# Softmax factors for two steps at once, later joins and transposes, and V copied by ScalarE in the first attention

### What does this kernel compute?

```python
dots = jnp.einsum('bhqd,bhkd->bhqk', q, k)          # 16 maps of 512 x 512 a batch
attn_w = jax.nn.softmax(dots, axis=-1)
lam = jnp.exp(jnp.sum(lambda_q1 * lambda_k1)) - jnp.exp(jnp.sum(lambda_q2 * lambda_k2)) + LAMBDA_INIT
attn_w = attn_w.reshape(B, H, 2, T, T)
attn_w = attn_w[:, :, 0] - lam * attn_w[:, :, 1]
attn = jnp.einsum('bhqk,bhkd->bhqd', attn_w, v)
...
```

### Which lines change?

The reciprocal and the factor are formed once for two steps, on two columns, in the odd step. The join of step n is done one step later in VectorE's list. The transposes, and with them the copies, the products and the output, come four steps behind instead of three; the transposes of an even step of the count now share a step with a product, and the projections, which keep their places (step 4 of a group for q and k, step 0 for V), now share one too. The copies of V for the later batches move from VectorE to ScalarE; those of the first batch were there before. The paths for GpSimd joins and VectorE copies, which were never taken, go.

```diff
-    LEAD, TURN = 2, 3
+    LEAD, TURN = 2, 4
...
             def turn(n):
-                if A.on_dve(n):
-                    pe.wait_ge(joined_dve, n + 1 - A.by_pool(n))
-                else:
-                    pe.wait_ge(joined_pool, A.by_pool(n))
+                pe.wait_ge(joined, n + 1)
                 if n:
-                    taken(n - 1)
+                    pe.wait_ge(taken, n)
...
+            def take_v(use):
+                b, half = use[1:]
+                act.wait_ge(projected, A.count[use])
+                if b >= 2:
+
+                    act.wait_ge(pv_done, 16 * (b - 1))
+                nc.scalar.activation(M.V0[b % 2][:, 2 * half:2 * half + 2, :], PS[:, A.bank(use):A.bank(use) + 2, :], ACT.Copy)\
+                  .then_inc(v_out, 1)
...
                 use = A.extra.get(n - 1)
-                if use is not None and use[0] == "qk":
-                    high(use)
+                if use is not None:
+                    if use[0] == "qk":
+                        high(use)
+                    else:
+                        take_v(use)
...
             def ratio(n):
 
                 g, b, hp, j, qt = A.tile(n)
+                pair = slice(n % 8 - 1, n % 8 + 1)
                 dve.wait_ge(exp_done, n + 1)
-                nc.vector.reciprocal(M.s2[:, n % 8:n % 8 + 1], M.s2[:, n % 8:n % 8 + 1]).then_inc(inverse, 1)
-                dve.wait_ge(inverse, n + 1)
-                nc.vector.scalar_tensor_tensor(out=M.cc[:, n % 8:n % 8 + 1], in0=M.s1[:, b, qt, 32 * hp + j:32 * hp + j + 1],
-                                               scalar=M.nlam[:, 0:1], in1=M.s2[:, n % 8:n % 8 + 1],
+                nc.vector.reciprocal(M.s2[:, pair], M.s2[:, pair]).then_inc(inverse, 1)
+                dve.wait_ge(inverse, n // 2 + 1)
+                nc.vector.scalar_tensor_tensor(out=M.cc[:, pair], in0=M.s1[:, b, qt - 1:qt + 1, 32 * hp + j],
+                                               scalar=M.nlam[:, 0:1], in1=M.s2[:, pair],
                                                op0=ALU.mult, op1=ALU.mult).then_inc(factor, 1)
...
-            for n in range(N + A.TURN + 1):
-                m = n - A.TURN
-                if 0 <= m < N and not A.on_act(m):
-                    take(m)
-                if n < N:
+            for n in range(N + 1):
+                if n < N and n % 2:
                     ratio(n)
-                    if A.on_dve(n):
-                        join(n)
+                if n:
+                    join(n - 1)
                 if n + A.LEAD < N:
                     maxima(n + A.LEAD)
                 use = A.extra.get(n - 1)
-                if use is not None:
-                    if use[0] == "qk":
-                        low(use)
-                    else:
-                        take_v(use)
+                if use is not None and use[0] == "qk":
+                    low(use)
```

More of the change, by code:

```diff
@@ L109, in output @@
         return k // 8 if k >= 0 and k % 8 == 0 and k // 8 < self.G else None
[L111 to L123, removed]
 def attention0(nc, M):
@@ L146, in attention0 @@
         v_out = sem("v_out")
-        v_first = sem("v_first")
         bounced = [sem(f"bounced{i}") for i in range(2)]
@@ L155, in attention0 @@
         factor = sem("factor")
-        scaled = sem("scaled")
-        joined_pool = sem("joined_pool")
-        joined_dve = sem("joined_dve")
+        joined = sem("joined")
         turned = sem("turned")
-        taken_act = sem("taken_act")
-        taken_dve = sem("taken_dve")
+        taken = sem("taken")
         pv_done = sem("pv_done")
@@ L211, in _ @@
             nc.gpsimd.memset(M.s1[:], 1.0).then_inc(s_set, 1)
-            for n in range(N):
-                if A.on_dve(n):
[L214 to L220, removed]
         @block.tensor
@@ L230, in slot @@
                         pe.wait_ge(lo_done, last[1] + 1)
-                    elif last[1] == 0:
-                        pe.wait_ge(v_first, last[2] + 1)
                     else:
-                        pe.wait_ge(v_out, 2 * (last[1] - 1) + last[2] + 1)
+                        pe.wait_ge(v_out, 2 * last[1] + last[2] + 1)
                 return A.bank(use)
@@ L265, in scores @@
                 mm.then_inc(scored, 1)
-            def taken(n):
-                if A.on_act(n):
-                    pe.wait_ge(taken_act, n + 1)
-                else:
-                    pe.wait_ge(taken_dve, n // 2 + 1)
             def turn(n):
-                if A.on_dve(n):
-                    pe.wait_ge(joined_dve, n + 1 - A.by_pool(n))
-                else:
-                    pe.wait_ge(joined_pool, A.by_pool(n))
+                pe.wait_ge(joined, n + 1)
                 if n:
-                    taken(n - 1)
+                    pe.wait_ge(taken, n)
                 for kt in range(4):
@@ L286, in product @@
                 if kt == 0:
-                    taken(8 * g + 7)
+                    pe.wait_ge(taken, 8 * g + 8)
                     if g:
                         pe.wait_ge(o_out, g)
[L291 to L294, removed]
+                    if hp == 0:
+                        pe.wait_ge(v_out, 2 * b + 2)
                 for j in range(2):
@@ L343, in take @@
                 nc.scalar.activation(turned_tile(n), PS[:, 6, :].rearrange("p (k q) -> p k q", q=P), ACT.Copy)\
-                  .then_inc(taken_act, 1)
+                  .then_inc(taken, 1)
+            def take_v(use):
[5 more added lines that the diff above has]
+                  .then_inc(v_out, 1)
             act.dma_start(M.Wqk[:, 0:1], M.Wqk_dram[:, 0:1]).then_inc(w_first, 16)
@@ L350, in _ @@
                 else:
-                    act.wait_ge(projected, A.count[use])
-                    nc.scalar.activation(M.V0[0][:, 2 * use[2]:2 * use[2] + 2, :], PS[:, A.bank(use):A.bank(use) + 2, :],
-                                         ACT.Copy).then_inc(v_first, 1)
+                    take_v(use)
             act.wait_ge(own, 2)
@@ L359, in _ @@
                 m = n - A.TURN
-                if 0 <= m < N and A.on_act(m):
+                if 0 <= m < N:
                     take(m)
                 use = A.extra.get(n - 1)
-                if use is not None and use[0] == "qk":
-                    high(use)
+                if use is not None:
+                    if use[0] == "qk":
+                        high(use)
+                    else:
+                        take_v(use)
                 g = A.output(n)
@@ L389, in ratio @@
                 g, b, hp, j, qt = A.tile(n)
+                pair = slice(n % 8 - 1, n % 8 + 1)
                 dve.wait_ge(exp_done, n + 1)
-                nc.vector.reciprocal(M.s2[:, n % 8:n % 8 + 1], M.s2[:, n % 8:n % 8 + 1]).then_inc(inverse, 1)
-                dve.wait_ge(inverse, n + 1)
-                nc.vector.scalar_tensor_tensor(out=M.cc[:, n % 8:n % 8 + 1], in0=M.s1[:, b, qt, 32 * hp + j:32 * hp + j + 1],
-                                               scalar=M.nlam[:, 0:1], in1=M.s2[:, n % 8:n % 8 + 1],
+                nc.vector.reciprocal(M.s2[:, pair], M.s2[:, pair]).then_inc(inverse, 1)
+                dve.wait_ge(inverse, n // 2 + 1)
+                nc.vector.scalar_tensor_tensor(out=M.cc[:, pair], in0=M.s1[:, b, qt - 1:qt + 1, 32 * hp + j],
+                                               scalar=M.nlam[:, 0:1], in1=M.s2[:, pair],
                                                op0=ALU.mult, op1=ALU.mult).then_inc(factor, 1)
[L397 to L411, removed]
             def join(n):
-                dve.wait_ge(factor, n + 1)
+                dve.wait_ge(factor, n // 2 + 1)
                 a, c = (M.Pr[:, (2 * n + i) % PRING, :] for i in range(2))
                 nc.vector.scalar_tensor_tensor(out=a, in0=c, scalar=M.cc[:, n % 8:n % 8 + 1], in1=a,
-                                               op0=ALU.mult, op1=ALU.add).then_inc(joined_dve, 1)
+                                               op0=ALU.mult, op1=ALU.add).then_inc(joined, 1)
             link = Links(dve, own)
```

### What did one profiled run look like?

The page is one execution under the profiler, slowest core; times in us unless marked ns, Lnnn a source line. Parts: engine busy times, 40 slices in busy tenths (PEclk is TensorE's granted clock), DMA queues, the critical chain, the costliest instruction groups (busy, mean ns, idle before and its releaser), DMA issues. The chain is left out here.

```text
span 1075.8 us, 15040 instructions
## 1 busy us (share of the span) xinstructions
PE 778.1 (72%) x4848; PEld 358.2 (33%) x4848; DVE 808.7 (75%) x1474; ACT 690.8 (64%) x1427; POOL 215.3 (20%) x227
## 2 busy tenths in 40 slices
PE   5787787787766897123024489999987399989996
PEld 2333333333332333000012112222216267656765
DVE  3999999999994742875977578799915657766776
ACT  3888888888985465221002158788862199869985
POOL 0000000000000000193002512412000056546654
PEclk8699999999999898656556569999978599999999
DMA  6123222132211500520000310120000000000000
GB/s 190 59 84 93 59 89 88 60 111 66 72 46 45 148 0 1 182 74 0 0 1 0 100 38 31 40 70 1 2 1 0 1 2 3 11 12 4 2 12 11
DMA packets 37996, 48.62 MB, mean 45 GB/s; under 512 B 4917, under 2 KB 29749, under 8 KB 37881
## 3 DMA queue, kind: packets, MB, share of 16 engines
q1 hardware_dynamic: 37768, 47.46, 14.4%
q10 hardware_dynamic: 144, 0.13, 0.0%
HBM read 30.74 MB, written 17.83 MB: 45 GB/s over the span
## 5 line engine op out<-in xcount | busy, mean ns | idle before, releaser
L775 DVE TENSOR_REDUCE neg_max<-PS 128x2 f32<-128x1024 f32 x128 | 149.9, 1220 | 30.6 <-PE PS L636 30.0
L1571 POOL CAST o<-o 128x512 f16<-128x512 f32 x144 | 120.7, 838 | 214.1 <-ACT o L1562 211.5
L727 ACT ACTIVATE exp_ring<-PS 128x512 f32<-128x512 f32 x256 | 133.7, 606 | 43.4 <-PE PS L666 43.4
L384 DVE TENSOR_REDUCE neg_max<-PS 128x2 f32<-128x1024 f32 x128 | 155.8, 1218 | 7.3 <-PE PS L263 7.3
L1631 DVE TENSOR_TENSOR o<-o 128x512 f16<-128x512 f32 x144 | 102.1, 718 | 56.8 <-POOL o L1571 35.8
L281 PE MATMUL PS<-ident,exp_ring 128*128 128x128 f32 x512 | 83.1, 286 | 46.8 <-ACT turned L343 46.0
L1523 PE MATMUL PS<-w_high,o 128*128 128x128 f16 x576 | 104.0, 219 | 7.0 <-DVE o L1631 7.0
L333 ACT ACTIVATE exp_ring<-PS,neg_max 128x512 f32<-128x512 f32 x128 | 88.7, 693 | 31.4 <-DVE neg_max L384 31.0
L1526 PE MATMUL PS<-w_high,o 128*128 128x128 f16 x576 | 103.8, 219 | 0.0
L1525 PE MATMUL PS<-w_low,o 128*128 128x128 f16 x576 | 103.8, 219 | 0.0
L281 PEld LDWEIGHTS PS<-ident,exp_ring 128*128 128x128 f32 x512 | 57.2, 144 | 130.4 <-DVE exp_ring L416 66.8
(11 more groups left out here) (212 smaller groups left out, 1492.6 us busy)
## 6 DMA issues: line engine op xcount, KB each, us to landing
q_scratch<-qk_parts SPq DMA_DIRECT2D x60, 128.0 KB, 1.8
k_scratch<-qk_parts SPq DMA_DIRECT2D x60, 128.0 KB, 1.8
q_stack<-q_scratch SPq DMA_DIRECT2D x17, 384.0 KB, 3.8
k_stack<-k_scratch SPq DMA_DIRECT2D x17, 384.0 KB, 4.6
qk_parts<-in_piwT SPq DMA_DIRECT2D x1, 2048.0 KB
w_stage<-in_fcT SPq DMA_DIRECT2D x8, 256.0 KB, 10.2
w_stage<-in_prT SPq DMA_DIRECT2D x8, 256.0 KB, 2.8
q_stack<-q_scratch SPq DMA_DIRECT2D x3, 512.0 KB, 3.5
```

The source lines that it names most:

```text
L384: nc.vector.tensor_reduce(M.nm0[:, n % 4, :], PS[:, bank:bank + 2, :], AX.X, ALU.max, negate=True)\
L727: nc.scalar.activation(M.Pr[:, n % RING, :], PS[:, 4 + n % 3, :], ACT.Exp, scale=A.scale).then_inc(exp_done, 1)
L775: nc.vector.tensor_reduce(cols, PS[:, bank:bank + 2, :], AX.X, ALU.max, negate=True).then_inc(freed, 1)
L1571: nc.gpsimd.tensor_copy(M.hh[n % Q][:], M.sq[n % Q][:]).then_inc(hi_done, 1)
```

### How long did it take before?

| what | value |
|---|---|
| time, median of 3 runs | 1083.55 us (1082.88 to 1084.37) |
| profiled execution | 1077.63 us, span 1075.8 us |
| VectorE busy over the span | 808.7 us (75%) |
| TensorE matmuls busy | 778.1 us (72%) |
| ScalarE busy | 690.8 us (64%) |

### What did the forecast say?

VectorE bounds the first attention, but ScalarE passes only 0.7 us a group, 11 us, about 15 with overlap, less 1.5 us longer drain: 1070 us predicted, range 1056 to 1081, chance of faster 0.83.

### What happened to the run time?

Change in run time: +1.3%.

| | kernel before | changed kernel |
|---|---|---|
| time, median of 4 runs each | 1083.22 us (1082.73 to 1084.37) | 1096.15 us (1093.17 to 1104.43) |
| profiled execution | 1077.63 us, span 1075.8 us | 1096.25 us, span 1094.4 us |

The ratio is 1.013, with a 95% interval of 1.0075 to 1.0186. Ratios here compare undisturbed runs alone and are not quotients of the medians shown. The last output copy of the first attention begins at 342.22 us in the profile of before and at 355.45 us in that of after: 13.2 us lie there, about as much as the medians differ. The profiled execution of before is a short one (1077.63 us) and is 5.4 us shorter behind that point too, where nothing was changed; why is open.

The account below looks back on a forecast made before the run.

Parts of the forecast that it names:

- VectorE was the limit: First attention: VectorE busy 38.87 of 40 us, TensorE clock granted in full, ScalarE busy 33.18 of 40.
- 35 us as the most that VectorE could give: First attention: pairing reciprocal to join saves 1.76 us a group, moved V copies 0.45; 35 us in 16 groups.
- the waits behind the projections: Product and projection in one step delay the next transposes: ScalarE waits 0.6 us a group, as much again for V projections.
- old waits: ScalarE's existing wait for the product that frees the transposed buffer, 0.93 us a group, was to stay.
- how much of ScalarE's idle time is gain: Of ScalarE's 3.3 us idle a group, 0.7 us was to become gain after deductions, 11 us in all.
- 0.45 for the V copies: V copies moved to ScalarE were to take at most 0.45 us a group of its idle time.
- the overlap: ScalarE instructions running back to back overlap, adding a few us and raising the gain from 11 to about 15 us.
- The other side: Product and projection in one step hold up scores and transposes; waits 4 us a group, about 1092 us; slower given 0.09.

### Why was the prediction wrong?

**Main cause.** With transposes, copies, products and output four steps behind, while the projections kept their places, each projection came to stand behind a product in the same TensorE step, and ScalarE's output copy came right behind its high copy (its copy of the projected q and k). TensorE then waited up to 2.02 us with nothing to do for the exponentials that free its next bank, its granted clock fell to half for some microseconds, twelve times between 60 and 325 us, and it ran late behind these places. In the kernel before the longest such wait was 0.9 us, as its waits from 60 to 320 us show:

```profile
PE PS L263 <- ACT exp_ring L335: 10.2, 12, 0.9
```

Multiplying zeros in that wait, with nothing moved, kept the clock at 1.00 and took the kernel from 1096.15 to 1081.81 us: the low clock costs 14.3 us. The other 18.4 us of the fourth step are waits and a longer drain at full clock: with three steps and the rest of the change kept, the kernel took 1063.46 us. So 1083.42 - 20.0 (factors in pairs, later joins, V copies on ScalarE) + 18.4 (crowded steps) + 14.3 (clock) = 1096.1 us. These parts are differences from one run to the next, so that they add up proves nothing. The ends of the first attention in the profiles (342.22 us before, 324.87 with three steps, 340.07 with zeros, 355.45 changed) give 17.4, 15.2 and 15.4 us for the same three.

**Right: VectorE was the limit, and the rest of the change takes time off.** The prediction put 35 us as the most that VectorE could give and said that ScalarE would let through only a part of it. With three steps the gain is 20.0 us. Over four groups in a row, two of them with a V projection, VectorE was busy 97% and ScalarE 85% before (73.27 to 151.93 us), and with three steps they are almost equally full, 93% and 92% (70.80 to 145.04 us).

**Right in sum: the waits behind the projections, at full clock.** The prediction put 0.6 us of new waits a group behind the projections of q and k and as much again on average behind those of V, 1.2 us a group. A group without a V projection takes 18.33 us with the clock held by zeros and 17.92 with three steps, one with a V projection 21.17 and 19.20: 0.41 and 1.97 us more, 1.19 us on average. That the size came out is in part luck, for the estimate charged ScalarE alone. The scores come late too: behind a V projection in the changed kernel TensorE stood 1.53 us before it could begin the scores, and VectorE then idled 1.64 us before its maxima. ScalarE's own idle time before the copies of the transposes, 2.1 us a group by the prediction (0.93 of old waits and 1.2 of new ones), was 2.5 us with the clock held (35.0 us in 110 steps) and 3.8 us in the changed kernel (48.7 us in 102 steps).

**Wrong in size: how much of ScalarE's idle time is gain.** The first step that failed was to take ScalarE's idle time, 3.3 us a group, less 0.45 for the V copies and 0.93 for an old wait, as gain: 1.9 us a group before the new waits, some 31 us, and about 35 with the overlap. With three steps, where the new waits are absent, the kernel gained 20.0 us, and four groups in a row went from 78.66 to 74.24 us, 1.1 us a group. Two terms were mis-sized. The 3.3 us was read from 220 to 260 us, a stretch that lies mostly in groups with a V projection (210.60 to 250.82 us); from 60 to 325 us ScalarE was idle 38.9 us in 109 steps, 2.9 us a group, and the two groups below, the second with a V projection, had 2.45 and 3.15 us in the kernel before:

```profile
112.84:131.94 19.10, 14.45 (x69) 6.13 (x68) 18.53 (x34) 16.65 (x44) 0.00 (x0) 1.00 0.29 84
131.94:151.93 19.99, 16.55 (x73) 6.72 (x72) 19.42 (x35) 16.84 (x44) 0.00 (x0) 1.00 0.26 80
```

And of this not 0.93 but 1.57 us a group stay idle with three steps (17.92 - 16.53 and 19.20 - 17.45 us). From 60 to 325 us ScalarE waits there not only for the products that free its buffer (10.9 us) but for the transposes (6.8 us) and the row maxima (6.3 us). So at full clock the gain of the other parts and the new waits cancel: 1081.81 us with zeros, no different from the kernel before, where the prediction said 1070. That is 11.8 us of its miss of 26.1.

**Missing: the clock, put at nothing.** The second step that failed, and the larger, 14.3 us of the miss: the prediction noted that the clock was granted in full and then costed every TensorE row at that clock. It did not ask whether the new order leaves TensorE without work for longer at a stretch than the old one. The fourth step put alone into the kernel before shows how much hung on this: 1097.79 us, 14.4 us slower, while a group with a V projection took 20.25 us where the clock stayed at 1.00, as before (19.99 and 20.23), and 22.81 us at a mean of 0.85. The rows carry the two levels: four transposes took 0.63 us at a granted 1.00 (2.4 GHz) and 1.11 us at 0.50 (1.2 GHz), and scores 0.60 and 1.06. The Trainium skill, "TensorE: Matmul & The Clock Gate", Part 1, says the same of the two levels, and that it is activity which releases the throttle. Here matmuls with a tile of zeros were enough to keep it released. The Trainium skill prices, in the section "HAM oscillation" of the same page, the loss at half of the throttled time; from the mean clock of 0.92 over 265 us that is an estimate of 2 x 0.08 x 265 x 0.5 = 21 us. The runs measured less, 14.3 us; that part of the slow time lies in waits for ScalarE anyway is a likely reason, but not one that a run shows.

**The other side came true, by another sum.** The prediction named a slower end of about 1092 us, by product and projection holding up the scores as well as the transposes and waits of 4 us a group. The place was right and so, nearly, was the time, but the time by luck: those waits alone end at 1081.81 us, no different from the kernel before; only the clock makes the change slower.

**The V copies were not the cause.** With the copies back on VectorE and four steps kept, the median was 1095.16 us, no run was below 1079.69 us, and TensorE's 2.0 us wait was still there. What their place is worth by itself is not settled.

### What carries over to other kernels?

When a stage is shifted against another on an in-order engine, list what each step then holds: here one number, four steps behind instead of three, brought two long TensorE pieces into one step and two ScalarE copies side by side, and cost 32.7 us, more than the 20.0 us that the rest of the change brought. Look for the longest stretches in which TensorE has nothing to do, not only at the sum of its waits, and read the granted clock in short windows: groups with the same work took 21.17 or 23.93 us by the clock alone. If a long wait can't be avoided, put work that is due anyway into it; with the product issued ahead of the waiting scores the kernel took 1073.27 us, 22.9 us less than the changed one. And take an engine's idle time from whole periods, here four groups, and ask of each piece what it waits for, before it is counted as room: of ScalarE's 2.9 us a group 1.57 us stayed idle.

### What did the runs show of the hardware?

Multiplying with a tile of zeros in TensorE's waits kept the granted clock at 1.00 from 60 to 325 us, and some 20 such pieces of 1.08 us cost nothing that the groups show (18.33 and 21.17 us with them, and without them where the clock stayed at 1.00). The clock is not the same at like places: behind the same wait of 2.02 us it fell in one group of the changed kernel (at 137.34 us; the next transposes took 1.11 us) and not in another (at 204.26 us):

```profile
204.26 0.60 PE L234 MATMUL PS<-k_stack,q_stack 96*128 96x512 f16 x2 [2.02 <-ACT exp_ring L295]
...
205.81 0.66 PE L243 MATMUL PS<-ident,exp_ring 128*128 128x128 f32 x4
```

It fell with eight of the twelve waits of 2.02 us and four of the six of 1.53 us. So one execution's groups of one kind differ by 1.36 us (19.69 and 18.33) and 2.76 us (23.93 and 21.17). With the V copies on VectorE, executions that were compared lie between 1079.69 us, at a mean clock of 0.861, and 1094.34 us, at 0.842.

Nor does the length of one wait tell it all. In the kernel before, TensorE waited up to 1.7 us for ScalarE's copy of the transposes, by its waits from 60 to 320 us, and the clock stayed at 1.00:

```profile
PE PS L281 <- ACT turned L343: 34.6, 40, 1.7
```

With the output copy one step earlier, six of eighteen waits of 1.53 us for the exponentials came with a low clock, and so did one of 1.25 us for the copy of the transposes. What else decides it these runs do not show.
